# Order of indirect gathers and scatters on GpSimd in a graph layer

## The edit

In group 8 the order stays as it was. In every later group but 24, 32 and 40, GpSimd issues two gathers (one tile), then the waits of the scatters, and then scatters and pairs of gathers in turn, with a scatter last. The wait for a free gather slot stands only ahead of the first gather of a group.

```diff
             def gather(n, tiles):
-                if n >= G_SLOTS:
+                if n >= G_SLOTS and 0 in tiles:
                     pool.wait_ge(centred, n - G_SLOTS + 1)
...
-            def accumulate(n):
+            def begin_scatters(n):
                 pool.wait_ge(comb_copied, n + 1)
                 pool.wait_ge(target_done, n + 1)
 
                 if n:
                     pool.wait_ge(accumulated, 16 * TILES * n)
                 pool.sem_inc(slots_free, 1)
+
+            def scatter(n, j):
+                pool.indirect_dma_start(
+                    msgs, bass.IndirectOffsetOnAxis(ap=target[:, n % UNROLL, j:j + 1], axis=0),
+                    comb[:, n % UNROLL, j, :], None, compute_op=ALU.add,
+                ).then_inc(accumulated, 16)
+
+            def accumulate(n):
+                begin_scatters(n)
                 for j in range(TILES):
-                    pool.indirect_dma_start(
-                        msgs, bass.IndirectOffsetOnAxis(ap=target[:, n % UNROLL, j:j + 1], axis=0),
-                        comb[:, n % UNROLL, j, :], None, compute_op=ALU.add,
-                    ).then_inc(accumulated, 16)
+                    scatter(n, j)
...
             for n in range(GROUPS):
...
-                gather(n, range(0, TILES // 2))
-                if n in CATCH_UP:
+                if n == ACC_FIRST:
+                    gather(n, range(0, TILES))
+                    pool.wait_ge(table_zeroed, 16 * (ZERO_PARTS + 2))
+                    accumulate(behind)
+                elif n in CATCH_UP:
+                    gather(n, range(0, TILES // 2))
                     accumulate(behind)
                     behind += 1
-                gather(n, range(TILES // 2, TILES))
-                if n == ACC_FIRST:
-                    pool.wait_ge(table_zeroed, 16 * (ZERO_PARTS + 2))
+                    gather(n, range(TILES // 2, TILES))
+                    accumulate(behind)
+                elif n > ACC_FIRST:
+                    gather(n, range(0, 1))
+                    begin_scatters(behind)
+                    for j in range(TILES):
+                        scatter(behind, j)
+                        if j < TILES - 1:
+                            gather(n, range(j + 1, j + 2))
+                else:
+                    gather(n, range(0, TILES))
                 if n >= ACC_FIRST:
-                    accumulate(behind)
                     behind += 1
```

## The computation

```python
h = jnp.maximum(_layernorm(x, axis=-1), 0.0)
# _L0_gnn_ref(h, edge_index, edge_attr_32, ...):
x_i = node_attrs[source]
x_j = node_attrs[target]
z = jnp.concatenate([x_i, x_j, edge_attrs], axis=-1)
h = jax.nn.sigmoid(z @ W_f + b_f) * jax.nn.softplus(z @ W_s + b_s)
message = jax.ops.segment_sum(h, source, num_segments=node_attrs.shape[0])
mean = jnp.mean(message, axis=0)
var = jnp.mean((message - mean) ** 2, axis=0)
normed = (message - mean) * jax.lax.rsqrt(var + BN_EPS) * gamma + beta
return node_attrs + normed
# and the layer's output is x + that
```

## Where the time went without the edit

| what | value |
|---|---|
| median of 3 runs | 1108.77 us (1108.59 to 1109.36) |
| the profiled execution: its own time / its span | 1109.04 us / 1106.6 us |
| stage one ends, stage two reads the table | about 903 us of the span |
| POOL busy in 300 to 500 us | 159.15 us of 200 |
| DVE busy in 300 to 500 us | 131.36 us of 200 |
| PE busy in 300 to 500 us, granted clock | 106.53 us of 200, 0.69 |
| first scatter of two successive groups starts at | 320.12 us and 337.75 us |
| last gather, last scatter start at | 836.92 us, 896.65 us |

### Profiler output for the unedited kernel

One profiled execution on the slowest core, in us unless ns is written; L12 is line 12 of the kernel. 1 busy time (PEld: TensorE's weight loads), 2 busy tenths in 40 slices (PEclk: granted clock), 3 DMA queues, 4 the chain that ended last, 5 costly groups with the idle time before them and its releaser, 6 DMA issues. The chain is left out here.

```text
span 1106.6 us, 11608 instructions
## 1 busy us (share of the span) xinstructions
PE 620.4 (56%) x2864; PEld 422.5 (38%) x2864; DVE 712.6 (64%) x1474; ACT 478.1 (43%) x1165; POOL 687.5 (62%) x596
## 2 busy tenths in 40 slices
PE   0305646463644573645763546654655636789878
PEld 0103534342433462424552424443434536533322
DVE  2202766575756694757675757765657866789779
ACT  0104646364554664554663545563545725500000
POOL 7773787778777878787878788878786620000000
PEclk9755676776767676667567767667657759999989
DMA  9955343434344444333333233423232349959999
GB/s 333 399 179 172 73 93 85 81 86 83 82 83 88 96 102 83 64 65 49 59 66 62 47 65 44 83 47 62 48 64 38 66 143 397 419 193 426 427 426 381
DMA packets 78298, 162.13 MB, mean 147 GB/s; under 512 B 39755, under 2 KB 46251, under 8 KB 69675
## 3 DMA queue, kind: packets, MB, share of 16 engines
q1 hardware_dynamic: 27947, 98.94, 24.5%
q0 software_dynamic: 40768, 19.31, 16.5%
q10 hardware_dynamic: 9536, 43.43, 9.7%
HBM read 93.87 MB, written 67.75 MB: 146 GB/s over the span
## 5 line engine op out<-in xcount | busy, mean ns | idle before, releaser
L385 POOL DMA_INDIRECT xg<-in_x_dram,ids x392 | 376.6, 961 | 120.8 <-issue 114.1
L398 POOL DMA_INDIRECT msgs_dram<-comb,target x196 | 309.8, 1581 | 89.0 <-issue 57.9
L562 DVE TENSOR_TENSOR msg<-gate,soft 128x256 f32<-128x256 f32 x49 | 20.9, 427 | 262.1 <-ACT gate L660 240.7
L697 ACT ACTIVATE comb<-bank_c 128x256 f32<-128x256 f32 x49 | 18.8, 384 | 346.0 <-remote 317.4
L750 PE MATMUL bank_c<-ident,eas 128*128 128x128 f32 x49 | 20.8, 424 | 250.9 <-ACT comb L697 170.8
L792 PE MATMUL bank_c<-msg,same 128*128 128x64 f32 x980 | 142.7, 310 | 9.1 <-ACT same L690 5.9
L792 PEld LDWEIGHTS bank_c<-msg,same 128*128 128x128 f32 x980 | 139.0, 227 | 10.4 <-ACT same L690 6.3
L781 PEld LDWEIGHTS ps_v<-w_z,z_t 128*128 128x128 f32 x392 | 92.0, 322 | 48.8 <-issue 48.8
L690 ACT ACTIVATE same<-same,one_col 128x512 f32<-128x512 f32 x196 | 107.7, 551 | 1.6
L750 PEld LDWEIGHTS bank_c<-ident,eas 128*128 128x128 f32 x49 | 8.7, 178 | 260.3 <-issue 259.9
L996 PE MATMUL ps_all<-y_kept,ident 128*128 128x512 f32 x196 | 98.8, 643 | 9.9 <-DVE m_buf L1106 9.9
(11 more groups left out here) (106 smaller groups left out, 993.1 us busy)
## 6 DMA issues: line engine op xcount, KB each, us to landing
m_buf<-msgs_dram SPq DMA_DIRECT2D x38, 1024.0 KB, 21.3
xn<-in_x_dram SPq DMA_DIRECT2D x48, 512.0 KB
out_dram<-m_buf ACTq DMA_DIRECT2D x20, 1024.0 KB, 10.2
msgs_dram<-zeros SPq DMA_DIRECT2D x11, 1536.0 KB
y_spill_dram<-y_kept ACTq DMA_DIRECT2D x19, 512.0 KB
y_kept<-y_spill_dram SPq DMA_DIRECT2D x9, 1024.0 KB, 22.0
msgs_dram<-zeros ACTq DMA_DIRECT2D x5, 1536.0 KB
xg<-in_x_dram,ids POOLq DMA_INDIRECT x392
```

The costliest lines, as they stand in the source:

```text
L385: pool.indirect_dma_start(xg[:, n % G_SLOTS, 2 * j + c, :], None, x, bass.IndirectOffsetOnAxis(ap=ids[:, c, n * TILES + j:n * TILES + j + ...
L398: pool.indirect_dma_start(msgs, bass.IndirectOffsetOnAxis(ap=target[:, n % UNROLL, j:j + 1], axis=0), comb[:, n % UNROLL, j, :], None, com ...
```

## Forecast, written ahead of the run

The prediction took GpSimd's issue to bound the kernel from group 9 to the last gather: 1108.8 + 18.5 (switches in 37 groups) + 1 (waits for landed scatters) = 1128 us, range 1117 to 1147.

## Measured

The edit cost 0.73% of the run time.

| | before | after |
|---|---|---|
| median | 1108.91 us (8 runs) | 1117.10 us (8 runs, 1114.60 to 1118.82) |
| ratio to before | | 1.0073, 95% interval 1.0062 to 1.0084 |
| profiled execution: own time / span | 1109.04 / 1106.6 us | 1114.88 / 1113.2 us |
| last gather starts at | 836.92 us | 855.65 us |
| last scatter set among the gathers ends at (A) | 845.38 us | 858.52 us |

The kernel is slower by 0.73%, less than half of what was forecast. All of it arises in stage one: B moves by 7.5 us. The profiled execution of after is one of its quick ones, so the profile accounts for some 6 of the 8 us.

The account below looks back on a forecast made before the run.

Parts of the forecast that it names:

- GpSimd's issue bounds the kernel until the last gather: From group 9 to the last gather, gathers wait for nothing but 0.3 us gaps; a group takes 17.6 us.
- A switch from one kind to the other has a price: First scatter behind gathers 1.62 us, later about 1.55; first gather behind scatters 1.02, others 0.95; semaphore waits not the cause.
- Its size, 0.5 us in a group: Four switches each way in an alternating group cost 0.5 us more than one, in 37 groups: 18.5 us.
- the 11 us that the forecast put on dearer gathers: In 37 alternating groups all gathers are first or second ones: eight cost 8.0 us a group, not 7.7.
- 7.4 had been forecast: In 37 alternating groups all scatters are first ones: four cost 6.5 us a group, not 6.3.
- The wait for landed scatters: Two gathers behind the last scatter: they span 2.9 us, landing takes 2.5; 0.4 us margin, 1 us put on it.
- The drain: Five scatter sets behind the last gather, partly paced by the messages, were to move along unchanged.
- The strongest way to "not slower": Switch price needs a long run before it; two gathers bring none: 1109 us. Chance within 0.2% 0.07, faster 0.06.

## Review

### Why the prediction had the direction right and the size wrong

The change made the kernel slower by 8.2 us (ratio 1.0073, 1.0062 to 1.0084); the forecast was slower by 19 us, 1128 us with a range from 1117 to 1147. The main cause: with gathers and scatters in turn GpSimd, whose issue sets the pace of stage one, comes to the end of its last scatter set among the gathers 13.1 us later, and 5.6 us of that come back before stage two. Of the 13 us some 9 are dearer issue and some 4 are idle time, most of it ahead of scatters that wait for landed ones; a second profile of the changed kernel has 9.9 and 2.0 us. What came back pays for more than half of the issue. Most of the net loss goes with a wait that stands too near: with four gathers in place of two between the last scatter and the wait for its landing the ratio fell from 1.0076 to 1.0018 on one chip. That edit also changes the order, and of the 4.9 us that its profile is shorter among the gathers 1.8 are less idle time and 3.1 shorter entries; so the idle time alone is not shown to be most of the loss.

**GpSimd's issue bounds the kernel until the last gather: right.** After the change the gathers still wait for nothing but the 0.3 us gaps, and VectorE waits 231.6 us in all for gathers.

**A switch from one kind to the other has a price, and the semaphore waits are not its cause: right. Its size, 0.5 us in a group, was the step that failed most.** Where nothing disturbs it, a group took 17.62 us and takes 17.85, 0.23 us more. The scatters went as said: all take 1.62 us. For the gathers the forecast took the prices behind a block of four scatters, 1.02 and 0.98 us, for those behind one. Behind one scatter they are 0.98 and 0.94 us; behind two (a kernel with four gathers, two scatters, four gathers, two scatters) they are 1.02 and 0.98 again. So the four pairs of gathers cost 7.7 us, as the eight had before, and not 8.0: of the 11 us that the forecast put on dearer gathers, this price brought nothing. Summed over the timeline from the first scatter to the end of the last set among the gathers, the gathers did cost 4.0 us more, but by something that the forecast did not have: 19 single gathers took 1.17 to 1.24 us (3 had taken over 1.05 before), 18 of them right behind the first scatter of a set. With them the median group is 18.04 us, not 17.85. With four gathers ahead of the wait only 5 gathers were over 1.05 us; what makes them long the profile doesn't say. The scatters cost 5.0 us more where 7.4 had been forecast: 9 us in place of 18.5 in all.

**The wait for landed scatters, two gathers behind the last of them, has 0.4 us of margin, and 1 us is enough for it: too little.** GpSimd's idle time among the gathers grew by 4.0 us in the profile, 3.2 us of it ahead of eight scatter sets, the longest 1.37 us where 0.3 is usual, and four of the eight sets started between 150 and 250 us. The profile names landed scatters for the longest alone. That the other seven are the same wait is concluded from their place, and from there being none with four gathers ahead of it. In the second profile the idle time grew by 2.0 us. The margin came from sets in the drain, beside which nothing else is gathered. The Trainium skill, "Perfetto Trace Analysis", section "DMA Instruction — SWDGE (GPSIMD)", says that such an entry ends when its descriptors are written and not when the data have landed. The trace agrees: with nothing between two sets, GpSimd stood idle 2.5 us behind the end of a scatter's entry.

**The drain (the last five scatter sets, behind the last gather) moves along unchanged: wrong, and with the other sign.** From the end of the last set among the gathers to stage two's first load the kernel before took 57.2 us, the changed one 51.6. In the kernel before, ScalarE's copy of a group's combined rows stood idle 8.6 us on average in 37 of 49 groups, for a releaser that the profile calls "remote", with TensorE done (4.6 us earlier in one such group). The last copy came 53.0 us behind the last gather's start, three of the five sets of the drain waited for their copies, and VectorE ended the stage behind the last of them. With gathers and scatters in turn this idle time is gone (no such wait in 49 groups), the last copy comes after 41.7 us, and the drain waits for landings. Alternating in groups 9 to 39 alone, or in 41 to 48 alone, also gave 50.1 and 50.9 us, so a lead gained early is kept. That the missing idle time is what brings the copies forward is read from these timelines; no run moved the copy alone. In 41 to 48 alone the costs are small and the return is whole: 0.9970 (0.9954 to 0.9986), faster than the kernel before.

**The strongest way to "not slower", that a short run brings about no price: half of it was true.** Behind a single scatter the second gather's price did vanish (0.94 us) and the first's fell from 1.02 to 0.98 us; that of the scatter did not.

What stays open. Why ScalarE's copy is held back while a block of four scatters is issued. It isn't the count of free slots: VectorE passed a wait for the same count 4.8 us or more ahead of the copy in all 37 groups, and with the copy's own wait for it exchanged the time (1.0001) and the number of idle times stayed. Nor does it take a block of four each time: with two scatters in a row at most 5 such idle times remain, all in the first 305 us. Nothing more was tried. And the executions of the changed kernel take 2.2 and 3.5 us more in the median than the profiled ones (1117.10 and 1116.66 against 1114.88 and 1113.21 us), which no profile accounts for.

### What to carry to other kernels

Where the issue of indirect DMAs is the bound, read the price of each position in a run, and do not carry the price behind a long run over to a short one. Ahead of interleaving, count what stands between the last scatter and the wait for its landing: here two gathers, 2.9 us with the gaps, were too few and with four no such idle time was left. And forecast the end of a stage by its own chain, since an order that only costs in the steady part can pay at the end; here it did best where it was used there alone (0.9970).

### What the runs showed of the hardware

- Where nothing disturbs them: a scatter entry takes 1.62 us as the first behind gathers, whether two, four or eight stand ahead, and 1.57, 1.55 and 1.54 us next. A gather takes 0.98 us behind one scatter, 1.02 behind two or four; the next one 0.94 and 0.98.
- Single gathers can take 1.17 to 1.24 us: 19 did among the gathers of the changed kernel, 18 of them right behind the first scatter of a set. In the kernel before 3 took more than 1.05 us.
- Sets of four scatters with nothing between them go by 9.65 us each, of which 2.5 us is idle time for the landing.
- TensorE's granted clock from 300 to 500 us was 0.69 in the kernel before and 0.54 in the changed one, with no more work (541 and 505 matmul entries recorded, 106.5 and 122.3 us busy). The 0.54 is near its lower level (1.2 GHz of 2.4). TensorE had idle time in both kernels, waiting mostly for ScalarE's copies before and for VectorE's rows, which wait for gathers, after; what moved the clock wasn't tested. GpSimd set the pace in both. The window of after (us, busy by engine, clock):

```profile
300.00:500.00 200.00, 122.30 (x505) 91.65 (x506) 120.01 (x283) 100.09 (x240) 159.36 (x133) 0.54 0.36 70
```
